# Graph attention kernel: si of the third batch by way of DRAM, warm-ups behind the first turn, W1 on ScalarE's DMA queue, the third x turned behind the first hop tile's exit

## The chip, the cores and the metric

The kernel runs on one core of one Trainium2 chip. The time is that of the device in microseconds (us) for one launch over 16 batches; lower is better.

## The reference

`x` is 16 x 512 x 256, `adj` 16 x 512 x 512, all in float32. With `X = x` and `A = adj`:

```
Xw = X @ Wv + bv
sj = Xw @ aw[:d, 0]
si = Xw @ aw[d:, 0]
e = leaky_relu(sj[:, None, :] + si[:, :, None] + ab[0], 0.2)
alpha_matrix = A * exp(e)
transition = alpha_matrix / (sum(alpha_matrix, -1) + 1e-12)
H = 0; Xk = X
for k in range(3):
    H = H + Xk @ Wk[k] + bk[k]
    Xk = transition @ Xk
out = layernorm(X + relu(H))
```

## The kernel before

Everything is written out by hand: each engine has one program, engines meet at semaphores, and the order of the instructions in the code is the order on the engine. Batches are processed one after the other and overlap: `iteration(b, ...)` of each engine holds the hops of batch `b`, the alphas and the wide features of the next batch (`n`), and narrow features, loads and turns of batches further ahead (`m`, `x`). FIRST to FIFTH are batches 0 to 4.

Each product is split in three: a value is cast to a "high" part (ScalarE, fp32r), the rest is the "low" part (VectorE or GpSimd), and TensorE adds high x high, high x low and low x high. The hops are evaluated from the inside: `g2 = X @ W2`, `g1 = (alpha @ g2) / rowsum + X @ W1` (hop 1), `h = (alpha @ g1) / rowsum + X @ W0 + bias` (hop 2), each over 4 tiles of 128 nodes.

- `turn_natural` (TensorE) transposes x of FIRST and SECOND; `turn_x` (VectorE, L728) turns the x of all later batches into `xt`, `high_x` (ScalarE, L578) and `low_x` (GpSimd, L976) split it into `xt_high` and `xt_low`.
- `features_b` (258 columns: X @ W0 and the columns sj and si) goes by `keep_xw0` (VectorE, L747, adds `bias_row`) to `xw0`. `features_a` (512 columns: X @ W2 and X @ W1) goes by `high_g2` (ScalarE) and `low_g2` (VectorE, L761, semaphore `g2_out`).
- si has to stand along the free dimension of all partitions. For the first SPREAD_BY_PE batches TensorE does that with four transposes (`spread_si`, L448) into `si_ps`. For the others VectorE turns it into `si_block` (`turn_si`), SP stores it to DRAM (`write_si`, L322) and loads it back to all partitions (`read_si`, L329) into `si_row`. `leaky` (ScalarE, L598) reads one or the other.
- `make_alpha` multiplies by the turned adjacency, `high_alpha` and `low_alpha` (GpSimd, L994) split it. `leave_hop1` (VectorE, L794, three instructions, semaphore `hop_out`) takes a hop tile out of one of three PSUM banks, and `high_g1` (ScalarE, L614) casts it.
- At the start TensorE runs `warm_up` products on zeros (L509), spreads `aw`, turns x of FIRST, adds the bias rows (`sum_bias`, L499 and L501) and then makes `first_features_b` (L406 to L408), which needs among others `folded_split` (VectorE, L930). W1 and W2 are cast by ScalarE at L693.

Where a batch's si is taken from is decided here:

```
if n.at < SPREAD_BY_PE:
    if j == 0:
        act.wait_ge(si_spread, n.at + 1)
    si = si_ps[:, :]
```

## Time and profile before

| | us |
|---|---|
| median of 3 runs | 341.3 (339.38, 341.30, 341.47) |
| the profiled execution | 340.75 |
| its span | 338.9 |
| TensorE busy | 329.7 |
| VectorE busy | 268.4 |
| ScalarE busy | 255.9 |
| GpSimd busy | 244.1 |

The span is from the first to the last instruction in the profile; the execution's own time is 1.85 us longer. In rows of the profile PE is TensorE, DVE is VectorE, ACT is ScalarE, POOL is GpSimd and SP is SyncE; `g` stands for `g1` and `g2`, `xw` for `xw0` and `xw1`, since numbers are left out of names.

### The profile page before, as it was taken

The page shows a single profiled execution, that of the slowest core. Times are in us where ns is not written, and L with a number is a line of the kernel's source. Part 1 is how long each engine was busy: PE and PEld are TensorE (multiplying, and loading weights), DVE is VectorE, ACT ScalarE, POOL GpSimd, SP SyncE. Part 2 cuts the span into 40 slices and gives each one's busy share as a digit, 9 for nine tenths or more (in the row PEclk, how much of TensorE's full clock was granted, in tenths as well). Part 3 has the DMA queues.
Part 4 walks back from the last instruction along what each step waited for, and adds up shares of the span by engine and source line. Part 5 has one row for each costly group of instructions (what it writes and reads, how often), then busy time and mean ns, then how long its engine had stood idle before and what let it go on. Part 6 is the DMA issues. An engine that isn't in the chain of part 4 may idle for free.

```text
span 338.9 us, 6862 instructions
## 1 busy us (share of the span) xinstructions
PE 329.7 (97%) x2345; PEld 308.9 (91%) x2345; DVE 268.4 (79%) x691; ACT 255.9 (76%) x604; POOL 244.1 (72%) x279
## 2 busy tenths in 40 slices
PE   8998999999999999999999999999999999999992
PEld 5897998999989899998999999899999989999991
DVE  5699888897877879787987868778897968777675
ACT  4377848878796987969698796969789695979741
POOL 4235977969787795968779596877959684777722
PEclk9999999999999999999999999999999999999998
DMA  7995829526656572766667266655526463222204
GB/s 207 262 219 122 176 74 180 138 90 156 188 125 174 143 168 86 167 168 126 159 151 179 79 163 174 127 159 150 129 66 153 126 124 95 95 64 62 64 1 124
DMA packets 85050, 45.83 MB, mean 135 GB/s; under 512 B 33299, under 2 KB 83223, under 8 KB 85016
## 3 DMA queue, kind: packets, MB, share of 16 engines
q1 hardware_dynamic: 82998, 44.09, 53.9%
q10 hardware_dynamic: 1954, 1.31, 1.3%
q8 instruction: 18, 0.29, 0.4%
q14 instruction: 16, 0.13, 0.1%
q0 software_dynamic: 64, 0.00, 0.0%
HBM read 36.97 MB, written 8.42 MB: 134 GB/s over the span
## 4 chain that ended last, share of the span: by engine, by line
PE 95%; DVE 2%; POOL 0%; issue 0%; POOLq 0%; ACT 0%; DVEq 0%
PE feat_ps L385 13%; PE feat_ps L383 13%; PE feat_ps L384 13%; PE hop_ps L463 9%; PE hop_ps L465 9%; PE hop_ps L464 9%; PE hop_ps L483 8%; PE hop_ps L480 8%; PE hop_ps L479 8%; PE feat_ps L509 1%; PE hop_ps L438 1%; DVE h L807 1%; DVE y L817 0%; DVE stats L824 0%; PE feat_ps L406 0%
## 5 line engine op out<-in xcount | busy, mean ns | idle before, releaser
L994 POOL TENSOR_TENSOR alpha_low<-expo,alpha_high 128x512 fp32r<-128x512 f32 x62 | 82.8, 1356 | 6.4 <-DVE alpha_high L774 6.4
L383 PE MATMUL feat_ps<-w_high,xt_high 128*128 128x512 f32 (+1 forms) x246 | 83.7, 340 | 0.0
L384 PE MATMUL feat_ps<-w_low,xt_high 128*128 128x512 f32 (+1 forms) x246 | 83.6, 340 | 0.0
L385 PE MATMUL feat_ps<-w_high,xt_low 128*128 128x512 f32 (+1 forms) x246 | 83.5, 340 | 0.0
L463 PE MATMUL hop_ps<-g_high,alpha_high 128*128 128x258 f32 x256 | 72.8, 284 | 1.0 <-DVE g L794 1.0
L465 PE MATMUL hop_ps<-g_high,alpha_low 128*128 128x258 f32 x256 | 72.3, 282 | 0.0
L981 POOL TENSOR_TENSOR g_low<-g,g_high 128x256 fp32r<-128x256 f32 x60 | 51.8, 863 | 27.8 <-ACT g_high L614 27.5
L464 PE MATMUL hop_ps<-g_low,alpha_high 128*128 128x256 f32 x256 | 71.8, 280 | 0.0
L483 PE MATMUL hop_ps<-g_low,alpha_high 128*128 128x256 f32 x240 | 67.1, 279 | 0.0
L480 PE MATMUL hop_ps<-g_high,alpha_low 128*128 128x256 f32 x240 | 67.1, 279 | 0.0
L479 PE MATMUL hop_ps<-g_high,alpha_high 128*128 128x256 f32 x240 | 67.0, 279 | 0.0
L619 ACT ACTIVATE squares<-y,total 128x256 f32<-128x256 f32 x60 | 30.5, 509 | 36.9 <-DVE y L817 36.2
L817 DVE SCALAR_TENSOR_TENSOR y<-h,x_res 128x256 f32<-128x256 f32 x64 | 49.0, 765 | 3.8
L385 PEld LDWEIGHTS feat_ps<-w_high,xt_low 128*128 128x128 f32 x246 | 46.3, 188 | 5.6
L383 PEld LDWEIGHTS feat_ps<-w_high,xt_high 128*128 128x128 f32 x246 | 46.3, 188 | 4.9
L384 PEld LDWEIGHTS feat_ps<-w_low,xt_high 128*128 128x128 f32 x246 | 46.3, 188 | 4.9
L761 DVE TENSOR_TENSOR g_low<-feat_ps,g_high 128x256 fp32r<-128x256 f32 x64 | 26.6, 416 | 29.4 <-ACT xw L584 27.5
L463 PEld LDWEIGHTS hop_ps<-g_high,alpha_high 128*128 128x128 f32 x256 | 48.3, 189 | 1.2 <-DVE g L794 1.2
L464 PEld LDWEIGHTS hop_ps<-g_low,alpha_high 128*128 128x128 f32 x256 | 48.6, 190 | 0.0
L465 PEld LDWEIGHTS hop_ps<-g_high,alpha_low 128*128 128x128 f32 x256 | 48.2, 188 | 0.0
L480 PEld LDWEIGHTS hop_ps<-g_high,alpha_low 128*128 128x128 f32 x240 | 45.1, 188 | 0.7
L479 PEld LDWEIGHTS hop_ps<-g_high,alpha_high 128*128 128x128 f32 x240 | 45.0, 188 | 0.6
(108 smaller groups left out, 699.6 us busy)
## 6 DMA issues: line engine op xcount, KB each, us to landing
a_blk<-in_adj_dram SPq DMA_DIRECT2D x62, 256.0 KB, 4.5
x_res<-in_x_dram SPq DMA_DIRECT2D x60, 128.0 KB, 2.5
out_dram<-y SPq DMA_DIRECT2D x60, 128.0 KB, 2.5
x_blk<-in_x_dram SPq DMA_DIRECT2D x56, 128.0 KB, 3.6
si_row<-si_nodes SPq DMA_DIRECT2D x13, 256.0 KB, 3.6
w_raw<-in_L_gnn_Wk_dram SPq DMA_DIRECT2D x3, 256.0 KB, 4.5
x_res<-in_x_dram ACTq DMA_DIRECT2D x4, 128.0 KB, 4.8
a_blk<-in_adj_dram ACTq DMA_DIRECT2D x2, 256.0 KB, 6.8
```

The costliest lines, as they stand in the source:

```text
L383: pe.matmul(ps, xh, w_high[:, dt, c0:c1], start=(dt == 0), stop=False)
L384: pe.matmul(ps, xh, w_low[:, dt, c0:c1], start=False, stop=False)
L385: mm = pe.matmul(ps, xl, w_high[:, dt, c0:c1], start=False, stop=(dt == DT - 1))
L463: pe.matmul(ps[:, 0:D + 2], ah, g2_high[:, j, :], start=(j == 0), stop=False)
L464: pe.matmul(ps[:, 0:D], ah, g2_low[:, j, :], start=False, stop=False)
L465: mm = pe.matmul(ps[:, 0:D + 2], al, g2_high[:, j, :], start=False, stop=(j == NT - 1))
L479: pe.matmul(ps, ah, g1_high[:, j, :], start=(j == 0), stop=False)
L480: pe.matmul(ps, al, g1_high[:, j, :], start=False, stop=False)
L483: mm = pe.matmul(ps, ah, g1_low[:, j, :], start=False, stop=(j == NT - 1))
L817: dve.scalar_tensor_tensor(out=y[:, b.slot, t, :], in0=h[:, t % 2, :], scalar=0.0, in1=x_res[:, b.slot, t, :], op0=ALU.max, op1=ALU.add, a ...
L981: pool.tensor_tensor(g1_low[:, t, :], g1[:, t, :], g1_high[:, t, :].bitcast(F32), ALU.subtract).then_inc(g1_split, 1)
L994: pool.tensor_tensor(alpha_low[:, n.slot, j, :], expo[:, j, :], alpha_high[:, n.slot, j, :].bitcast(F32), ALU.subtract).then_inc(alpha_spl ...
```

## The change

The start is put in another order: `sum_bias` moves into `first_features_b`, behind its first half, so that the warm-ups follow the turn of x directly; the cast of the bias moves behind the casts of W0, its low part from GpSimd to VectorE, and the copy of `bias_row` behind the casts of W1 and W2. W1 is loaded by ScalarE's DMA queue, ahead of the adjacency of FIRST, and ScalarE's half of the residual of SECOND leaves later. SPREAD_BY_PE goes from 3 to 2, so that the si of THIRD takes the way over DRAM. VectorE turns the x of THIRD behind the exit of the first hop tile of FIRST, and ScalarE casts it behind the first exponential of SECOND. In the iteration of SECOND all `high_g1` go ahead of the first `leaky`, and `make_alpha(n, 0)` goes behind two `keep_xw0`.

```
-SPREAD_BY_PE = 3
+SPREAD_BY_PE = 2
...
-            for c, k in enumerate((2, 1)):
-                sp.dma_start(w_raw[:, :, c * D:(c + 1) * D], wk_d[k]).then_inc(wa_loaded, 16)
+            sp.dma_start(w_raw[:, :, 0:D], wk_d[2]).then_inc(wa_loaded, 16)
...
                             mm.then_inc(featB_done, 1)
+                    if dt == 0:
+                        sum_bias()
...
-                    if b == SECOND:
-                        spread_si(n)
...
             turn_natural(FIRST)
-            sum_bias()
             warm_up(WARM_UPS[2])
...
             act.copy(aw_row[:, :, :].rearrange("p m e -> p (m e)"), aw_ps).then_inc(aw_kept, 1)
+            act.dma_start(w_raw[:, :, D:2 * D], wk_d[1]).then_inc(wa_loaded, 16)
...
             high_x(FIRST, 1)
-            act.wait_ge(bias_summed, 1)
-            act.copy(bias_row[:, :], bias_ps).then_inc(bias_sum_kept, 1)
+            for q in range(NQ // 2, NQ):
+                act.dma_start(x_res[q * Q:(q + 1) * Q, SECOND.slot], res_d[SECOND.at, q]).then_inc(res_loaded[SECOND.slot], 16)
...
-            high_x(THIRD, 0)
-            high_x(THIRD, 1)
...
             low_w0(1)
+            dve.wait_ge(bias_high_made, 1)
+            dve.tensor_tensor(bias_low[:, :], bias_rows[:, :], bias_high[:, :].bitcast(F32),
+                              ALU.subtract).then_inc(bias_split, 1)
             low_x(FIRST, 1)
...
-                make_alpha(n, 0)
+                if b != SECOND:
+                    make_alpha(n, 0)
                 if b == SECOND:
                     keep_xw0(FOURTH, 0)
                     keep_xw0(FOURTH, 1)
+                    make_alpha(n, 0)
...
-                if m and m != THIRD:
+                if m:
                     turn_si(m)
...
-            turn_x(THIRD, 0)
-            turn_x(THIRD, 1)
```

TensorE at the start, from the turn of the first x on, before:

```order
L438 MATMUL hop_ps<-ident,x_res 128x128 x7
L499 MATMUL hop_ps<-bias_high,ones 128x258 [waits bias_high_made]
L501 MATMUL hop_ps<-bias_low,ones 128x258 [waits bias_split]
L509 MATMUL feat_ps<-warm 128x512 [waits warm_made]
L509 MATMUL feat_ps<-warm 128x512 x2
L406 MATMUL feat_ps<-w_high,xt_high 128x258 [waits w0_split,xt_split,folded_split]
```

The same place in the changed kernel, and the end of the first half of `first_features_b`:

```order
L439 MATMUL hop_ps<-ident,x_res 128x128 x7
L510 MATMUL feat_ps<-warm 128x512 [waits warm_made]
L510 MATMUL feat_ps<-warm 128x512 x2
L405 MATMUL feat_ps<-w_high,xt_high 128x258 [waits w0_split,xt_split,folded_split]
...
L500 MATMUL hop_ps<-bias_high,ones 128x258 [waits bias_high_made]
L502 MATMUL hop_ps<-bias_low,ones 128x258 [waits bias_split]
L405 MATMUL feat_ps<-w_high,xt_high 128x258 [waits w0_split,xt_split]
```

The two bias products moved from ahead of the warm-ups to behind the first 12 feature products.

VectorE at the end of the features of SECOND and the first exit of hop 1 of FIRST, before:

```order
L747 TENSOR_TENSOR xw<-feat_ps,bias_row 128x258 [waits featB_done] x2
L728 STREAM_TRANSPOSE xt<-x_blk 128x4x4x32 [waits x_loaded0]
L728 STREAM_TRANSPOSE xt<-x_blk 128x4x4x32
L789 TENSOR_SCALAR rowsum<-hop_ps 128x1 [waits hop1_done]
L792 RECIPROCAL inv_sum<-rowsum 128x1 [waits rowsum_made]
L794 SCALAR_TENSOR_TENSOR g<-hop_ps,inv_sum,xw 128x256 [waits inv_sum_made]
```

The same place in the changed kernel:

```order
L754 TENSOR_TENSOR xw<-feat_ps,bias_row 128x258 [waits featB_done] x2
L796 TENSOR_SCALAR rowsum<-hop_ps 128x1 [waits hop1_done]
L799 RECIPROCAL inv_sum<-rowsum 128x1 [waits rowsum_made]
L801 SCALAR_TENSOR_TENSOR g<-hop_ps,inv_sum,xw 128x256 [waits inv_sum_made]
L735 STREAM_TRANSPOSE xt<-x_blk 128x4x4x32 [waits x_loaded0]
L735 STREAM_TRANSPOSE xt<-x_blk 128x4x4x32
```

The two turns of x moved behind the exit's three instructions.

ScalarE at the beginning of the iteration of SECOND, behind the squares of FIRST, before:

```order
L598 ACTIVATE expo<-si_ps,xw 128x512 [waits alpha_split,si_spread]
L604 ACTIVATE expo<-expo 128x512 [waits leaky_done]
L614 CAST g_high<-g 128x256 [waits hop_out,hop2_done]
L598 ACTIVATE expo<-si_ps,xw 128x512 [waits alpha_split]
L604 ACTIVATE expo<-expo 128x512 [waits leaky_done]
L614 CAST g_high<-g 128x256 [waits hop_out]
```

The same place in the changed kernel:

```order
L612 CAST g_high<-g 128x256 [waits hop_out,hop2_done]
L612 CAST g_high<-g 128x256 [waits hop_out] x3
L596 ACTIVATE expo<-si_row,xw 128x512 [waits alpha_split,si_loaded]
L602 ACTIVATE expo<-expo 128x512 [waits leaky_done]
L596 ACTIVATE expo<-si_row,xw 128x512 [waits alpha_split]
L602 ACTIVATE expo<-expo 128x512 [waits leaky_done]
```

The first `leaky` of THIRD now reads `si_row`, waits for its load, and has four casts of `g1` ahead of it instead of behind and between. On SP the store and the load for it come in behind the adjacency loads of the first iteration and ahead of the next x.

## Rows read from the trace of the kernel before

**Rows 1.** The page, busy time, share of the span and instructions of each engine.

```profile
PE 329.7 (97%) x2345; PEld 308.9 (91%) x2345; DVE 268.4 (79%) x691; ACT 255.9 (76%) x604; POOL 244.1 (72%) x279
```

**Rows 2.** TensorE's waits over the span: line, releaser, us in total, times, longest.

```profile
PE hop_ps L463 <- DVE g L794: 1.0, 1, 1.0
```

**Rows 3.** TensorE's order of time at the start: start, duration, instruction, count.

```profile
5.49 1.91 PE L438 MATMUL hop_ps<-ident,x_res 128*128 128x128 f32 x8
...
8.84 1.65 PE L509 MATMUL feat_ps<-warm 128*128 128x512 f32 x3
10.28 0.42 PE L406 MATMUL feat_ps<-w_high,xt_high 128*128 128x258 f32 x1
10.50 0.42 PE L407 MATMUL feat_ps<-w_low,xt_high 128*128 128x258 f32 x1
...
12.14 0.28 PE L406 MATMUL feat_ps<-w_high,xt_high 128*128 128x258 f32 x1
...
13.92 0.39 PE L418 MATMUL feat_ps<-w_high,xt_high 128*128 128x512 f32 x1
```

**Rows 4.** One stretch: busy time of each engine, then clock, DMA share, GB/s.

```profile
15.00:16.00 1.00, 1.00 (x7) 0.85 (x6) 0.99 (x2) 0.69 (x1) 0.00 (x0) 1.00 0.42 100
```

**Rows 5.** VectorE's and ScalarE's order of time at the start.

```profile
8.28 0.71 DVE L930 TENSOR_TENSOR w_low<-w_raw,w_high 128x4 fp32r<-128x4 f32 x1
...
10.90 1.14 ACT L693 CAST w_high<-w_raw 128x512 fp32r<-128x512 f32 x2 [1.58 <-DMA w_raw<-in_L_gnn_Wk_dram]
```

**Rows 6.** Landing times: `w_raw`, then `a_blk` and SECOND's `x_res` on ScalarE's queue.

```profile
DMA to landing us min/median/max: 4.0/4.5/7.0
...
DMA to landing us min/median/max: 6.4/6.8/7.1
...
DMA to landing us min/median/max: 6.8/7.2/7.6
```

**Rows 7.** VectorE's and TensorE's order of time at the first exit.

```profile
27.56 1.30 DVE L728 STREAM_TRANSPOSE xt<-x_blk 128x512 f32<-128x512 f32 x2
...
29.13 0.48 DVE L794 SCALAR_TENSOR_TENSOR g<-hop_ps,inv_sum,xw 128x256 f32<-128x256 f32 x1
...
29.67 0.39 PE L463 MATMUL hop_ps<-g_high,alpha_high 128*128 128x258 f32 x1 [0.98 <-DVE g L794]
```

**Rows 8.** A stretch (PE, PEld, DVE, ACT, POOL busy), then VectorE's and TensorE's order.

```profile
28.29:39.10 10.81, 9.83 (x60) 8.53 (x59) 9.38 (x24) 10.74 (x25) 8.85 (x9) 1.00 0.68 145
...
37.02 0.97 DVE L761 TENSOR_TENSOR g_low<-feat_ps,g_high 128x256 fp32r<-128x256 f32 x2 [0.85 <-ACT xw L584]
...
38.20 0.28 PE L383 MATMUL feat_ps<-w_high,xt_high 128*128 128x258 f32 x1
```

**Rows 9.** Iteration of SECOND: order of time of VectorE, TensorE, ScalarE and GpSimd.

```profile
45.70 0.42 DVE L747 TENSOR_TENSOR xw<-feat_ps,bias_row 128x258 f32<-128x258 f32 x1
...
48.18 0.60 PE L448 MATMUL si_ps<-ident,xw 128*128 128x128 f32 x4
48.54 0.37 PE L463 MATMUL hop_ps<-g_high,alpha_high 128*128 128x258 f32 x1
...
48.82 0.69 ACT L598 ACTIVATE expo<-si_ps,xw 128x512 f32<-128x512 f32 x1 [2.40 <-PE si_ps L448]
...
55.94 3.00 POOL L976 TENSOR_TENSOR xt_low<-xt,xt_high 128x512 fp32r<-128x512 f32 x2 [0.82 <-ACT xt_high L578]
...
62.67 4.19 POOL L994 TENSOR_TENSOR alpha_low<-expo,alpha_high 128x512 fp32r<-128x512 f32 x3
...
61.71 0.28 PE L383 MATMUL feat_ps<-w_high,xt_high 128*128 128x258 f32 x1
...
69.53 0.28 PE L463 MATMUL hop_ps<-g_high,alpha_high 128*128 128x258 f32 x1
```

**Rows 10.** Landing times of the output stores, then of the loads of `si_row`.

```profile
DMA to landing us min/median/max: 1.7/2.4/3.9
...
DMA to landing us min/median/max: 3.1/3.6/4.0
```

More of the change, by code:

```diff
@@ L629, in iteration @@
             def iteration(b, n=None, x=None, last=None):
+                if b == SECOND:
+                    for t in range(NT):
+                        high_g1(b, t)
                 if n:
@@ L632, in iteration @@
                     exponential(n, 0)
-                high_g1(b, 0)
+                if b == FIRST:
+                    high_x(THIRD, 0)
+                    high_x(THIRD, 1)
+                if b != SECOND:
+                    high_g1(b, 0)
                 if n:
@@ L636, in iteration @@
                     exponential(n, 1)
-                high_g1(b, 1)
+                if b != SECOND:
+                    high_g1(b, 1)
                 if n:
                     leaky(n, 2)
-                high_g1(b, 2)
+                if b != SECOND:
+                    high_g1(b, 2)
                 if n:
@@ L643, in iteration @@
                     leaky(n, 3)
-                high_g1(b, 3)
+                if b != SECOND:
+                    high_g1(b, 3)
                 if n:
@@ L673, in _ @@
             act.copy(aw_row[:, :, :].rearrange("p m e -> p (m e)"), aw_ps).then_inc(aw_kept, 1)
+            act.dma_start(w_raw[:, :, D:2 * D], wk_d[1]).then_inc(wa_loaded, 16)
             for q in range(NQ // 2, NQ):
                 act.dma_start(a_blk[q * Q:(q + 1) * Q, FIRST.slot], a_d[FIRST.at, q]).then_inc(a_loaded[FIRST.slot], 16)
-            for q in range(NQ // 2, NQ):
-                act.dma_start(x_res[q * Q:(q + 1) * Q, SECOND.slot], res_d[SECOND.at, q]).then_inc(res_loaded[SECOND.slot], 16)
             high_x(FIRST, 0)
-            act.wait_ge(bk_loaded, 16)
-            act.wait_ge(ab_loaded, 16)
-            act.wait_ge(bias_dot_made, 1)
-            act.copy(bias_high[:, :], bias_rows[:, :]).then_inc(bias_high_made, 1)
             act.wait_ge(w0_loaded, 16)
@@ L687, in _ @@
             act.copy(w_high[:, 1, WA:WA + D], w_raw[:, 1, WA:WA + D]).then_inc(w0_high_made[1], 1)
+            act.wait_ge(bk_loaded, 16)
+            act.wait_ge(ab_loaded, 16)
+            act.wait_ge(bias_dot_made, 1)
+            act.copy(bias_high[:, :], bias_rows[:, :]).then_inc(bias_high_made, 1)
             high_x(FIRST, 1)
-            act.wait_ge(bias_summed, 1)
-            act.copy(bias_row[:, :], bias_ps).then_inc(bias_sum_kept, 1)
+            for q in range(NQ // 2, NQ):
+                act.dma_start(x_res[q * Q:(q + 1) * Q, SECOND.slot], res_d[SECOND.at, q]).then_inc(res_loaded[SECOND.slot], 16)
             act.wait_ge(wa_loaded, 2 * 16)
@@ L693, in _ @@
                 act.copy(w_high[:, dt, 0:WA], w_raw[:, dt, 0:WA]).then_inc(wa_high_made, 1)
+            act.wait_ge(bias_summed, 1)
+            act.copy(bias_row[:, :], bias_ps).then_inc(bias_sum_kept, 1)
             leaky(FIRST, 0)
@@ L836, in iteration @@
                     if b == FIRST and t == 0:
+                        turn_x(THIRD, 0)
+                        turn_x(THIRD, 1)
                         turn_adj(n, 0)
@@ L847, in iteration @@
                     return
-                make_alpha(n, 0)
+                if b != SECOND:
+                    make_alpha(n, 0)
                 if b == SECOND:
@@ L1066, in _ @@
             pool.memset(var_eps[:, :], VAR_EPS)
-            pool.wait_ge(bias_high_made, 1)
-            pool.tensor_tensor(bias_low[:, :], bias_rows[:, :], bias_high[:, :].bitcast(F32),
-                               ALU.subtract).then_inc(bias_split, 1)
             pool.wait_ge(w0_high_made[0], 1)
```

## The prediction

> **What bounds the kernel now.** I read the busy shares first, then what TensorE waited for, then the order of time around each edit. TensorE is busy 329.7 of 338.9 us [rows 1]. Apart from the first operand, its longest wait is 1.0 us for `g`, once [rows 2]; after 29.67 us nothing stops it until the tail. So another engine's time counts only where it becomes late for TensorE, and each edit is worth what it does to TensorE's queue in the first three iterations. The profiled execution took 340.75 us, 1.85 us more than its span, and lies 0.55 us under the median of 341.3.
>
> **Start.** TensorE turns x from 5.49 us, makes the two bias products, three warm-ups from 8.84 us, and the first real product at 10.28 us. Real products of 258 columns start 0.22 us apart there (1.2 GHz); from the tenth, at 12.14, the remaining 15 take until 13.92, 0.119 us each (2.4 GHz) [rows 3]. The clock column reads 1.00 all along [rows 4, 8], so the spacing is the better witness: the clock rose near 12.1, with TensorE busy without a gap since 8.84.
>
> After the change the warm-ups start when the turn ends, near 7.3 (8 transposes, 1.91 us from 5.49, less the tail that overlaps the next). Three of them take 1.44 us (8.84 to 10.28) and end at 8.7. The first product then needs `folded_split`, VectorE's L930, done at 8.28 + 0.71 = 8.99 [rows 5]; ScalarE's casts ahead of it lose the bias cast, so it is not later. I take 9.05: 1.23 us earlier than 10.28, with a gap of 0.3 us before it. The bias products come back as two of 258 columns, 0.43 us, after the first 12 products: 9.05 + 12 x 0.215 + 0.43 = 12.06. If the clock rises at 12.1 as before, the other 12 take 1.42 us and end at 13.48, where before the wide products began at 13.92 [rows 3]: **-0.45 us**. With a low clock throughout the gain would be 1.23 - 0.43 = 0.8; with a high one throughout, 0.2 (the warm-ups of before would have ended by 9.5).
>
> The bias split, now on VectorE, and the later `xt_low` behind it are needed by TensorE at 12.06 and ready by 10.8: 8.99, plus two short subtractions of at most 0.71 each and one `xt_low` like it, is still 11.1 [rows 5]. Without that cover each 0.1 us would be paid in full.
>
> **W1 on ScalarE's queue.** ScalarE stood 1.58 us until 10.90 for W1 [rows 5], and TensorE did not wait for what follows from it. Now W1 is issued at about 4.6. Bounds: 4.0 us, the fastest of the W transfers, and 7.1 us, the slowest 256 KB block on ScalarE's queue [rows 6], so it lands between 8.6 and 11.7. From the landing T two casts (1.14) and the bias row (0.37) end at T + 1.5, and four `keep_xw0` take 1.43 more, against si's transposes at about 14.17 (0.69 behind 13.48): no cost up to T = 11.2, 0.45 at 11.7. I take 10, since it is alone at the head of that queue: **0**. Its issue lies in time in which ScalarE waited for the turn anyway. The second half of SECOND's residual leaves at about 9.0 instead of 5.5. The old ones took 6.8 to 7.6 us [rows 6], which would give 15.8 to 17.1 against a need near 16.7; as the transfers' share falls to 0.42 at 15 us [rows 4] I take it as in time, with 0.4 us as the bound.
>
> **The third x.** VectorE's L728 stands ahead of the exit L794 at 29.13, and TensorE starts its next product at 29.67, after 0.98 us idle [rows 7]. Its four transposes of si ahead of that last 0.60 us, so they began at 28.09; where nothing is in the way the next product starts 0.36 us after the first of them (48.18 and 48.54 in [rows 9]). With the exit first (rowsum, reciprocal and `g`, 0.83 us), it is done at 28.4 and TensorE goes on at 28.45: 1.22 us earlier. What is late next is ScalarE. It was busy 10.74 of the 10.81 us from 28.29 to 39.10 [rows 8], beginning with the casts of the third x. The same casts stay in that chain, but it now begins with `leaky`, which may start 0.64 us after the transposes do (48.18 to 48.82 in the next iteration [rows 9]), at 28.73: 0.44 us later, while TensorE is 1.22 earlier. TensorE needs from it `g2_high`, then VectorE's L761 (the first of two from 37.02, done near 37.45), against the feature tile at 38.20 [rows 8]. Now it is done near 37.9, and the tile, ready at 36.98, starts at 37.95: **-0.25 us** is left of 1.22. GpSimd starts `xt_low` some 1.6 us later, but its alphas ended 2.4 us ahead of their need.
>
> **The third si.** Removed: four transposes in TensorE's queue, 48.18 to 48.54, and the 0.09 us by which the product behind them is longer than its 0.28 elsewhere [rows 9]: **-0.44 us**. Added: a small turn on VectorE (0.21), a 2 KB store and a 256 KB load on SP, in series. `leaky(THIRD, 0)` began at 48.82 [rows 9]. Now (in times of before, as the start's shift moves all alike): VectorE's last `keep_xw0` started at 45.70 [rows 9] and ended at 46.04; ScalarE's chain above makes it 0.3 later and the turn ends at 46.6. The store: output stores landed after 1.7 (least), 2.4 (median) and 3.9 us [rows 10]; I take 2.2, as SP's queue is empty there. The load: 3.1, 3.6, 4.0 us [rows 10]; I take 3.1, which was that of the load at 61.23 with the queue just drained. So `leaky` may start at S = 46.6 + 2.2 + 3.1 = **51.9**, between 51.4 and 54.6.
>
> When is that too late? From `leaky` at 48.82 to the end of both `xt_low` of FIFTH (55.94 + 3.00) took 10.1 us, of which four `g1` casts of 0.3 us now go ahead: 8.9. So S + 8.9 against the second group of `features_b(FIFTH, 0)` at 61.71 - 0.69 = 61.0. GpSimd then needs 7.9 us for the alphas (58.94 to 62.67 + 4.19), S + 16.8 against the last source of `hop1(THIRD, 0)`, 69.53 - 0.69 = 68.8 [rows 9]. Both turn critical at S near **52.0**, and from there each us of S is a us of time. At 51.9 the cost is 0, with 0.1 us in hand.
>
> Queued behind it: SP stands in the two waits from about 46.6 to 49, ahead of the next x (turned at 61.8, 8 us after it can land) and of the residual, needed an iteration later: **0**. VectorE's `make_alpha(THIRD, 0)` waits for the exponential at S + 1.3 = 53.2, with two turns of x (1.3) and `keep_xw0(FOURTH, 2)` behind, which TensorE needs near 56.5: 0.9 us in hand.
>
> The Trainium skill, "DMA: Bandwidth & Descriptors", section "Anatomy of one DMA", puts about 2.0 us of fixed time on every DMA, most of it the receipt of the write, longest for HBM. An estimate by that page gives 4.0 us and 0.6 for the bytes of the load, against my 5.3; the sum would be the same.
>
> **Sum.** -0.45 + 0 - 0.25 - 0.44 = -1.14 us: 340.75 becomes 339.6, and the median 341.3 becomes 340.2. I forecast **339.9 us**.
>
> **Rivals.**
> (A) *The si trip is late.* At S = 54.6 the cost is 2.6 us and the sum +1.5: 342.2 from the profiled time, 342.8 from the median, slower than before. Any cost begins at S = 52.0, a net loss at 53.1. For it: only 0.1 us in hand, and the medians of both transfers lie above what I took. Against: no other transfer is in SP's queue then. Chance 0.25, mostly with a cost of 0.5 to 1.5 us (340.4 to 341.4).
> (B) *The clock rises earlier.* Full products now stand right behind the turn, where two bias products of 3 rows and a gap stood. If the 14 products up to 12.06 in my start took 0.119 us instead of 0.215, 1.35 us would come back: 338.5. Against: the gap before 9.05 is new, and a later rise is as possible. Chance 0.2.
> The Trainium skill, "TensorE: Matmul & The Clock Gate", "Part 4: PE-mode transpose", says that transposes do not count as activity for the clock as products do. By that rule the place of the warm-ups behind them matters, and the time is that of this rival.
> (C) *TensorE's lead is lost* behind ScalarE and VectorE, and W1 lands late: the change gives only the transposes: 340.3 to 340.9. Chance 0.1.
> My own case, within 0.6 us of 339.9, has 0.45.
>
> **How the numbers follow.** The range runs from B (338.5, and 338.3 if reckoned from the profiled time alone) to A's far end, less its last tenth: 338.3 to 342.4. Measurements of this kernel can tell about 1% (3.4 us) from no change; the runs of before alone span 2.1 us. Faster than 337.9 needs B with everything else at its best: 0.05. Slower than 344.7 needs S beyond 56: 0.03. Within 1%: 0.92.
>
> **What would show it.** The first real product near 9.05 us and the first wide one near 13.5; no idle time of TensorE for `g` near 28, and instead a wait of the first feature tile of THIRD for `g2_out` (about 0.9 us); `leaky(THIRD, 0)` 5.3 us after the turn of si; the second `xt_low` of FIFTH ending just ahead of TensorE's need. I am wrong if a new wait of over 0.5 us stands on `features_b(FIFTH, 0)` or `hop1(THIRD, 0)`, or if the clock rises at another time.

## The result, and the profile after

| | before | after |
|---|---|---|
| median, us | 341.38 (339.16 to 341.97, 22 runs) | 343.34 (341.39 to 344.89, 22 runs) |
| ratio to before, 95% interval | | 1.0059 [1.0042, 1.0075] |
| profiled execution, us | 340.75 | 343.38 |
| its span, us | 338.9 | 341.6 |

The changed kernel is slower by 0.6%. It is less than the 1% that I had called the limit for this kernel, but with 22 runs each the interval lies wholly above 1. The forecast was 339.9 us, in a range of 338.3 to 342.4: the time lies above the range and on the other side of before. The profiled execution of the changed kernel lies on its median, that of before 0.6 us under; so the spans differ by 2.7 us (341.6 against 338.9) where the medians differ by 1.96. The 2.7 can be followed step by step. One execution of w1_early_on_act below, 346.88 us, was in a slower state of the chip and is left out of that kernel's figures.

TensorE works as long as before [rows 1]; the difference is waiting.

```profile
PE 329.5 (96%) x2341; PEld 307.6 (90%) x2341; DVE 268.9 (79%) x693; ACT 256.3 (75%) x604; POOL 242.8 (71%) x278
```

TensorE's waits over the span, as in [rows 2]: line, releaser, us in total, times, longest.

```profile
PE feat_ps L419 <- DVE xw L754: 2.1, 1, 2.1
...
PE feat_ps L405 <- DVE w_low L941: 1.1, 1, 1.1
PE feat_ps L382 <- DVE g_low L768: 0.7, 1, 0.7
```

The 1.0 us for `g` is gone as forecast, and 0.7 for `g_low` stands in its place, as forecast too. New and not forecast are the waits at L419 and L405. The larger, 2.1 us, stands ahead of the first wide product. The chain that ended last says where it comes from (start, duration, what):

```profile
4.58 8.85 DMA w_raw<-in_L_gnn_Wk_dram
...
13.46 1.14 ACT w_high L700 x2
14.59 0.28 ACT bias_row L702
...
14.90 0.44 DVE xw L754
...
15.38 0.51 PE feat_ps L419
```

For 8.85 us the whole kernel hangs on one transfer: W1, issued on ScalarE's queue at 4.58. Behind it stand the two casts, then the copy of `bias_row`, which the change had put behind them, then the first `keep_xw0`, then TensorE. The wait shows at the first wide product, one step ahead of the transposes of si that I had named, but the chain is as costed: si's transposes start at 16.38, 2.92 us behind W1, where I had 1.5 + 1.43. Only T was wrong, 13.46 where I took 10 and allowed 11.7.

The order of time of TensorE at the start, answering to [rows 3], shows the gain and how it went:

```profile
7.05 1.44 PE L510 MATMUL feat_ps<-warm 128*128 128x512 f32 x3
9.58 0.39 PE L405 MATMUL feat_ps<-w_high,xt_high 128*128 128x258 f32 x1 [1.10 <-DVE w_low L941]
9.81 0.28 PE L406 MATMUL feat_ps<-w_low,xt_high 128*128 128x258 f32 x1
9.93 0.28 PE L407 MATMUL feat_ps<-w_high,xt_low 128*128 128x258 f32 x1
...
13.04 0.28 PE L407 MATMUL feat_ps<-w_high,xt_low 128*128 128x258 f32 x1
15.38 0.51 PE L419 MATMUL feat_ps<-w_high,xt_high 128*128 128x512 f32 x1 [2.06 <-DVE xw L754]
```

The products stand 0.12 us apart from the second one on (2.4 GHz), where before the first nine had started 0.22 apart. The narrow products are over at 13.32 instead of 13.9, though the first came late, and then TensorE stands until 15.38, 1.46 later than the 13.92 of before. The transposes of si for SECOND start at 16.38 (14.61 before): the kernel is 1.77 us behind here and adds 0.9 in the next 60 us.

### The profile page after: what moved, and what is told of

Its sections match the earlier page's. It is cut to its first block, busy times and chain, and to the rows that moved or that the text cites. A ratio compares the mean times of both kernels' runs of the same rounds, so it can differ in the third digit from the quotient of the medians.

```text
span 341.6 us, 6858 instructions
## 1 busy us (share of the span) xinstructions
PE 329.5 (96%) x2341; PEld 307.6 (90%) x2341; DVE 268.9 (79%) x693; ACT 256.3 (75%) x604; POOL 242.8 (71%) x278
## 4 chain that ended last, share of the span: by engine, by line
PE 80%; DVE 9%; DMA 4%; ACT 3%; issue 1%; POOL 1%; POOLq 0%; DVEq 0%
PE feat_ps L384 11%; PE feat_ps L382 11%; PE feat_ps L383 11%; PE hop_ps L464 8%; PE hop_ps L466 8%; PE hop_ps L465 8%; PE hop_ps L484 7%; PE hop_ps L481 7%; PE hop_ps L480 7%; DMA w_raw<-in_L_gnn_Wk_dram 3%; DVE y L824 2%; DVE h L814 1%; DMA si_row<-si_nodes 1%; DVE xw L754 1%; DVE at L743 1%
## 5 line engine op out<-in xcount | busy, mean ns | idle before, releaser
L824 DVE SCALAR_TENSOR_TENSOR y<-h,x_res 128x256 f32<-128x256 f32 x64 | 50.5, 789 | 3.8
L988 POOL TENSOR_TENSOR xt_low<-xt,xt_high 128x512 fp32r<-128x512 f32 x28 | 39.7, 1438 | 13.7 <-ACT xt_high L576 13.7
L464 PEld LDWEIGHTS hop_ps<-g_high,alpha_high 128*128 128x128 f32 x256 | 48.3, 189 | 0.5 <-DVE g L801 0.4
```

Of the source, the lines that this page charges most:

```text
L464: pe.matmul(ps[:, 0:D + 2], ah, g2_high[:, j, :], start=(j == 0), stop=False)
L824: dve.scalar_tensor_tensor(out=y[:, b.slot, t, :], in0=h[:, t % 2, :], scalar=0.0, in1=x_res[:, b.slot, t, :], op0=ALU.max, op1=ALU.add, a ...
```

## The third x and the third si after the change

VectorE and TensorE at the first exit, answering to [rows 7], then at the first feature tile of THIRD, answering to [rows 8]:

```profile
29.79 0.48 DVE L801 SCALAR_TENSOR_TENSOR g<-hop_ps,inv_sum,xw 128x256 f32<-128x256 f32 x1
30.19 1.29 DVE L735 STREAM_TRANSPOSE xt<-x_blk 128x512 f32<-128x512 f32 x2
...
39.36 0.97 DVE L768 TENSOR_TENSOR g_low<-feat_ps,g_high 128x256 fp32r<-128x256 f32 x2 [0.61 <-ACT xw L582]
...
39.84 0.39 PE L382 MATMUL feat_ps<-w_high,xt_high 128*128 128x258 f32 x1 [0.67 <-DVE g_low L768]
```

The exit now stands ahead of the turns, and TensorE passes it without a wait. At 39.84 it stands idle for 0.67 until `g_low`: ScalarE's chain, which was just in time before, is now the later one.

The way of si over DRAM (VectorE, SP, ScalarE), answering to the start of [rows 9]. SPq and ACTq are the issues of a transfer.

```profile
48.72 0.21 DVE L762 STREAM_TRANSPOSE si_block<-xw 128x32 f32<-128x32 f32 x1
...
48.96 0.62 SPq L322 DMA_DIRECT2D si_nodes<-si_block  x1
50.65 0.35 SPq L329 DMA_DIRECT2D si_row<-si_nodes  x1
...
53.94 0.48 DVE L801 SCALAR_TENSOR_TENSOR g<-hop_ps,inv_sum,xw 128x256 f32<-128x256 f32 x1
...
54.45 0.41 ACT L612 CAST g_high<-g 128x256 fp32r<-128x256 f32 x1 [0.97 <-DVE g L801]
54.81 0.72 ACT L596 ACTIVATE expo<-si_row,xw 128x512 f32<-128x512 f32 x1
```

The load at 50.65 landed after:

```profile
DMA to landing us min/median/max: 4.1/4.1/4.1
```

So si was there at 54.75. But the fourth of the casts that the change puts ahead of `leaky(THIRD, 0)` waited for VectorE's fourth exit, and ended at the same moment. `leaky` began at 54.81. Taking off the 1.73 us by which this part of the program is late (`hop1(SECOND, 0)` starts at 47.05 instead of 45.32), S is 53.1 in times of before, against 51.9 forecast and the 52.0 from which it costs. Half of the 1.2 us comes ahead of the trip: the turn of si ended at 48.93, 47.2 in times of before, where I had 46.6.

TensorE pays for it in small sums that only its weight loads show (PEld; each waits for the operand that the product behind it needs):

```profile
58.61 0.19 PEld L382 LDWEIGHTS feat_ps<-w_high,xt_high 128*128 128x128 f32 x1 [0.45 <-DVE xw L754]
...
63.16 0.19 PEld L382 LDWEIGHTS feat_ps<-w_high,xt_high 128*128 128x128 f32 x1 [0.30 <-DVE g_low L768]
63.74 0.19 PEld L382 LDWEIGHTS feat_ps<-w_high,xt_high 128*128 128x128 f32 x1 [0.16 <-POOL xt_low L988]
...
75.30 0.19 PEld L464 LDWEIGHTS hop_ps<-g_high,alpha_high 128*128 128x128 f32 x1 [0.39 <-DVE g L801]
```

Before, no weight load waited between 36 and 84 us. GpSimd shows the chain behind the third row:

```profile
61.15 2.54 POOL L988 TENSOR_TENSOR xt_low<-xt,xt_high 128x512 fp32r<-128x512 f32 x2 [5.47 <-ACT xt_high L576]
...
67.40 4.18 POOL L1006 TENSOR_TENSOR alpha_low<-expo,alpha_high 128x512 fp32r<-128x512 f32 x3
```

`xt_low` ends at 63.69, 8.88 us after `leaky` (8.9 forecast), and the alphas at 71.58, 16.77 after it (16.8 forecast), 0.09 ahead of the product that needs them at 71.67. A measure that is free of the start is the distance from the transposes of si for SECOND (TensorE, 16.38) to the first wide feature product of FOURTH (76.83): **60.45 us against 59.59 before**. The third x and the third si together thus cost 0.86 in the trace. I call it the distance below.

## The experiments

All eleven compute the whole reference. Ratios are to the kernel before, measured in the same sitting, with 95% intervals. The last three columns are of the one profiled execution.

| kernel | median (range), us | ratio | profiled, us | si of SECOND at | distance |
|---|---|---|---|---|---|
| w1_on_sp | 340.55 (340.03 to 341.33) | 0.9971 [0.9958, 0.9983] | 340.63 | 13.58 | 60.44 |
| w1_moved_alone | 342.97 (342.5 to 344.3) | 1.0057 [1.0031, 1.0082] | 344.19 | 18.03 | 59.60 |
| w1_alone_on_act_queue | 343.44 (341.79 to 343.98) | 1.0067 [1.0043, 1.0091] | 341.79 | 14.91 | 60.44 |
| w1_early_on_act | 342.07 (339.9 to 344.72) | 1.0032 [0.9999, 1.0066] | 344.49 | 17.55 | 60.38 |
| start_alone | 339.54 (339.13 to 340.91) | 0.9957 [0.9932, 0.9982] | 339.65 | 13.54 | 59.59 |
| third_x_alone | 340.99 (339.57 to 341.79) | 0.9993 [0.9971, 1.0014] | 341.01 | 14.96 | 59.55 |
| start_and_third_x | 339.58 (339.08 to 340.4) | 0.9963 [0.9942, 0.9984] | 339.86 | 13.80 | 59.59 |
| third_si_alone | 341.82 (339.58 to 342.7) | 1.0022 [0.9997, 1.0047] | 341.81 | 15.41 | 59.92 |
| si_by_pe_again | 342.93 (340.5 to 343.89) | 1.0017 [0.9992, 1.0041] | 342.35 | 16.24 | 59.54 |
| g1_casts_first | 342.96 (341.54 to 344.71) | 1.0048 [1.0025, 1.007] | 341.74 | 15.06 | 60.16 |
| fourth_cast_behind | 340.6 (339.87 to 343.03) | 0.9998 [0.9972, 1.0024] | 340.85 | 13.83 | 60.51 |

The last two columns account for the whole span: in each of these traces, and in those of before (14.61 and 59.59) and of the changed kernel (16.38 and 60.45), the span is their sum and another 264.65 to 264.78 us. So all that these edits do happens in the start and in the distance.

A trace speaks for its own execution. Four of them lie far from their kernel's median: w1_moved_alone 1.2 us above it, w1_early_on_act 2.4 above, w1_alone_on_act_queue 1.65 below (the fastest execution of that kernel) and g1_casts_first 1.2 below. All four have W1 on ScalarE's queue.

**w1_on_sp: the changed kernel with W1 back on SP's queue.**

```
-            sp.dma_start(w_raw[:, :, 0:D], wk_d[2]).then_inc(wa_loaded, 16)
+            for c, k in enumerate((2, 1)):
+                sp.dma_start(w_raw[:, :, c * D:(c + 1) * D], wk_d[k]).then_inc(wa_loaded, 16)
...
-            act.dma_start(w_raw[:, :, D:2 * D], wk_d[1]).then_inc(wa_loaded, 16)
```

> The changed kernel with W1 back on SP's queue, behind W2; everything else of the change stays. Theory 1 (W1 starves on ScalarE's queue: it landed at 13.46 us, and the 2.06 us wait of the first wide product comes from it): W1 lands near 11, the first wide product starts within 0.3 us of the end of the second half of the first features, and the time falls by 1.5 to 2.0 us against the changed kernel, to about 341.5. Theory 2 (the transfers of the start are late as a whole in this order, whichever queue W1 is on): W1 lands near 13 again and the time stays near 343.3.

340.55 us: this one line turns a slower kernel into a faster one. ScalarE and TensorE at the start:

```profile
8.44 0.36 PE L406 MATMUL feat_ps<-w_high,xt_high 128*128 128x258 f32 x1 [0.29 <-DVE w_low L941]
...
10.66 1.14 ACT L700 CAST w_high<-w_raw 128x512 fp32r<-128x512 f32 x2 [1.84 <-DMA w_raw<-in_L_gnn_Wk_dram]
...
12.58 0.50 PE L420 MATMUL feat_ps<-w_high,xt_high 128*128 128x512 f32 x1 [0.42 <-DVE xw L754]
```

W1 is there 2.80 us earlier (10.66 for 13.46), the transposes of si start 2.80 us earlier (13.58 for 16.38), and the span is 2.8 us shorter (338.8 for 341.6). The medians, from different sittings, differ by 2.79. Even here TensorE waits 0.42 us for what follows from W1, so with this start the last harmless landing is 10.24, not the 11.2 of my threshold: a start that comes out faster than reckoned moves the threshold with it.

**w1_moved_alone: the kernel before, with W1 issued by ScalarE behind the copy of `aw_row`.**

```
-            for c, k in enumerate((2, 1)):
-                sp.dma_start(w_raw[:, :, c * D:(c + 1) * D], wk_d[k]).then_inc(wa_loaded, 16)
+            sp.dma_start(w_raw[:, :, 0:D], wk_d[2]).then_inc(wa_loaded, 16)
...
+            act.dma_start(w_raw[:, :, D:2 * D], wk_d[1]).then_inc(wa_loaded, 16)
             for q in range(NQ // 2, NQ):
                 act.dma_start(a_blk[q * Q:(q + 1) * Q, FIRST.slot], a_d[FIRST.at, q]).then_inc(a_loaded[FIRST.slot], 16)
```

> The kernel before with one edit: W1 is issued by ScalarE's queue behind the copy of aw_row, as in the change. Theory 1: W1 lands near 13.5 instead of 10.9, the first wide product waits for keep_xw0, and the time is 1.2 to 1.8 us above the kernel before. Theory 2: no difference from before.

Slower by 0.57%, so the move is costly by itself, as expected. The trace shows another mechanism than the one expected, but it is of an execution 1.2 us above the median. W1 landed at 12.21, after 7.6 us, and TensorE did not wait for what follows from it. Ahead of that, ScalarE had five issues in a row, since here the residual of SECOND is still issued before the first cast:

```profile
6.77 2.05 ACTq L677 DMA_DIRECT2D x_res<-in_x_dram  x2
...
8.86 0.59 ACT L577 CAST xt_high<-hop_ps 128x512 fp32r<-128x512 f32 x1 [3.70 <-issue]
...
9.80 0.58 PE L498 MATMUL hop_ps<-bias_high,ones 3*128 3x258 f32 x1 [2.36 <-ACT bias_high L682]
```

The last two issues took 2.05 us, and the first cast began 2.3 us later than in the changed kernel (6.58). TensorE stood 2.36 us, and its narrow products were slow until 16.9. In the changed kernel the residual's issues stand behind the casts, so this is not its mechanism. Nor does it need W1's move: in third_si_alone, whose start is that of before, the same two issues took 1.97 us in place of 1.03, the first cast began at 7.49, and TensorE stood 1.03 us for the cast of the bias.

```profile
5.49 1.97 ACTq L682 DMA_DIRECT2D x_res<-in_x_dram  x2
```

So what W1's move costs by itself in a usual execution is open; its sum, 0.57%, is measured.

**w1_alone_on_act_queue: the changed kernel, with ScalarE's half of the first adjacency issued by SP.** W1 is then alone on ScalarE's queue until the residual.

```
-            load_a(FIRST, range(NQ // 2))
+            load_a(FIRST)
...
-            for q in range(NQ // 2, NQ):
-                act.dma_start(a_blk[q * Q:(q + 1) * Q, FIRST.slot], a_d[FIRST.at, q]).then_inc(a_loaded[FIRST.slot], 16)
```

> The changed kernel with ScalarE's half of the first adjacency moved to SP's queue behind SP's own half, so that nothing of ScalarE's queue competes with W1 for 3 us after its issue. If W1's 8.8 us come from the adjacency that shares ScalarE's queue with it: it lands near 9 and the time falls to 341. If they come from the backlog of SP's queue: it lands at 12 or later and the time stays near 343.3 (the adjacency may then be late too).

No gain by the medians (1.0067). In the trace, the fastest of its executions, W1 took 7.4 us, and ScalarE's casts waited:

```profile
11.98 1.14 ACT L698 CAST w_high<-w_raw 128x512 fp32r<-128x512 f32 x2 [3.10 <-DMA w_raw<-in_L_gnn_Wk_dram]
```

g1_casts_first below has the adjacency behind W1 again, and there W1 took 7.5 us. What stands behind W1 on its own queue is therefore not what makes it slow. The DMA queues from 6 to 9 us (packets, MB, share of 16 engines; q1 is SP's queue, q10 ScalarE's) say more. Before:

```profile
q1 hardware_dynamic: 674, 0.54, 69.8%
q10 hardware_dynamic: 434, 0.22, 27.3%
```

The changed kernel:

```profile
q1 hardware_dynamic: 1198, 0.72, 100.5%
q10 hardware_dynamic: 74, 0.08, 11.9%
```

This experiment:

```profile
q1 hardware_dynamic: 1036, 0.60, 78.9%
q10 hardware_dynamic: 53, 0.05, 5.8%
```

W1 is 0.26 MB. In these 3 us SP's queue moved 0.72 MB in the changed kernel and ScalarE's 0.08. The Trainium skill, "DMA: Bandwidth & Descriptors", section "Queues, rings and completion order", says that each DMA engine takes turns between the queues that have work, a packet at a time. Turn for turn, the two queues would have had shares of one order here, as long as both had packets ready at each engine; the trace has nine to one, and does not agree, unless W1's packets were not ready, which it does not show. From 9 to 12 us, when SP's transfers thin out (0.33 MB), ScalarE's queue moves 0.41. The times of the packets of both queues together are 97% of the engines' span before, 112% in the changed kernel and 85% here, where W1 still took 7.4 us; so it is not shown either that the engines had no room for it. Why ScalarE's queue is served so little until then no run shows.

**w1_early_on_act: the changed kernel with W1 issued at 2.2 us, right behind `bv`.**

```
             act.dma_start(bv_sb[:, :, :], bv.rearrange("(o h e) -> o h e", o=1, h=1)).then_inc(bv_loaded, 16)
+            act.dma_start(w_raw[:, :, D:2 * D], wk_d[1]).then_inc(wa_loaded, 16)
...
-            act.dma_start(w_raw[:, :, D:2 * D], wk_d[1]).then_inc(wa_loaded, 16)
```

> The changed kernel with W1 still on ScalarE's queue but issued at about 2.2 us, behind bv and ahead of the copy of aw_row, instead of 4.6. If W1 is late because it is issued when SP's queue has its backlog in front: it lands by about 8, the wait of the first wide product goes and the time is 340.5 or less. If ScalarE's queue is served late whatever the time: it lands at 10.5 or later and the time stays above 341.5. The loads of wv and W0 on SP's queue may land later, up to 1 us, since W1 shares the engines with them; then the first product is late by as much.

W1 was there early: ScalarE casts it at 10.29 without a wait. But in this trace, of an execution 2.4 us above the median, what is needed first came late. VectorE and ScalarE:

```profile
7.01 0.43 DVE L935 CUSTOM_DVE_ANT_0 scratch<-wv_sb,aw_row 128x256 f32<-128x256 f32 x1 [2.11 <-DMA wv_sb<-in_L_gnn_Wv_dram]
...
8.79 0.41 ACT L687 CAST w_high<-w_raw 128x256 fp32r<-128x256 f32 x1 [1.61 <-DMA w_raw<-in_L_gnn_Wk_dram]
...
13.82 0.38 ACT L702 COPY bias_row<-hop_ps 128x258 f32<-128x258 f32 x1 [2.40 <-PE hop_ps L502]
```

Wv came 1.2 us later than before (the dots start at 7.01, not 5.80) and W0 held its cast until 8.79. TensorE's first half then ran slowly, so the bias products were late and `bias_row` waited 2.40 us. The runs scatter over 4.8 us: five of eleven took 339.9 to 340.7, as w1_on_sp does, and the others 342.1 to 344.7. An early issue on the other queue took W1's wait away, but here two other loads, Wv and W0, landed late; how often that happens one trace does not tell.

**start_alone: the kernel before, with only the order of the start changed, W1 on SP.** It is the changed kernel less W1's move, the third x and the third si.

```
+                    if dt == 0:
+                        sum_bias()
...
             turn_natural(FIRST)
-            sum_bias()
             warm_up(WARM_UPS[2])
```

> The kernel before with only the order of the start changed: warm-ups directly behind the turn of x, the bias products behind the first 12 real products, the bias casts and the copy of bias_row later, ScalarE's half of SECOND's residual later; W1 stays on SP's queue. If the parts add up: 339.6 to 339.8, 0.5% faster than before, and the real products run at the high clock from 8.6 to 10.1 us on instead of 12.1. If the third x and the start only pay together: 340.3 or more.

339.54 us, the fastest kernel of all with start_and_third_x: -1.68 by the medians of this sitting and -1.5 by the ratio; the traces have -1.1 (13.54 for 14.61). My forecast for this step was -0.45. TensorE:

```profile
7.05 1.63 PE L511 MATMUL feat_ps<-warm 128*128 128x512 f32 x3
8.48 0.52 PE L406 MATMUL feat_ps<-w_high,xt_high 128*128 128x258 f32 x1
...
10.08 0.39 PE L407 MATMUL feat_ps<-w_low,xt_high 128*128 128x258 f32 x1
10.30 0.29 PE L408 MATMUL feat_ps<-w_high,xt_low 128*128 128x258 f32 x1
...
12.84 0.40 PE L420 MATMUL feat_ps<-w_high,xt_high 128*128 128x512 f32 x1
```

Two causes are to be seen. The first product starts at 8.48, not at the 9.05 that I took, with no gap; and the spacing falls from 0.22 to 0.12 at 10.30, not at 12.1.

**third_x_alone: the kernel before, with only the third x moved.**

```
                     if b == FIRST and t == 0:
+                        turn_x(THIRD, 0)
+                        turn_x(THIRD, 1)
                         turn_adj(n, 0)
...
+                if b == FIRST:
+                    high_x(THIRD, 0)
+                    high_x(THIRD, 1)
```

> The kernel before with only the third x moved behind the first exit (VectorE's turns, ScalarE's casts behind the first exponential). The prediction's step: 0.98 us of idle time before the last tile of hop 1 goes, and 0.7 us or so comes back as a wait of the first feature tile of THIRD for g_low: 0.25 us faster than before, 341.1. Rival from the traces of the changed kernel: 0.05 us, the wait takes all of it.

0.9993, no difference. The distance is 59.55 for 59.59. Counted from start to start, the product behind the four transposes comes 0.42 us after them instead of 1.58, a gain of 1.16; the feature tile below starts 1.05 us after the product ahead of it instead of 0.12, and the next one 0.23 after it, a loss of 1.04:

```profile
38.40 0.39 PE L383 MATMUL feat_ps<-w_high,xt_high 128*128 128x258 f32 x1 [0.68 <-DVE g_low L762]
```

**start_and_third_x: the changed kernel with W1 on SP and si of THIRD by TensorE.**

```
-SPREAD_BY_PE = 2
+SPREAD_BY_PE = 3
...
+                    if b == SECOND:
+                        spread_si(n)
```

> The changed kernel with W1 on SP's queue and the third-si part undone: what stays is the order of the start and the third x. If the parts add up (W1 on ScalarE's queue +2.8 by the run without it, the third-si part +0.9 by its landmarks): 0.9 us faster than the changed kernel with W1 on SP's queue (340.55), so about 339.6, and 1.7 us faster than before. If the third-si part costs nothing because something else waits anyway: 340.5.

339.58 us, equal to start_alone: what is good in the change is all in the start. Both beat the kernel before and the changed one.

**third_si_alone: the kernel before, with only the third si over DRAM and the orders that go with it.** The diff is the inverse of the third-si part of the one above, with the four `high_g1` ahead of `leaky` and `make_alpha(n, 0)` behind two `keep_xw0`.

> The kernel before with only the third-si part (si of THIRD by DRAM, four g1 casts ahead of leaky, make_alpha(THIRD, 0) behind two keep_xw0). If the late leaky costs what the landmarks say (1.35 us against 0.44 saved): 0.9 us slower than before, 342.2, with waits on the features of FIFTH and in the first hop tile of THIRD. If the part is worth its removed transposes: 340.8.

1.0022, with 1 just inside the interval; the distance is 0.33 longer than before though the transposes (0.44) are gone, so the wait for si costs some 0.8 in this trace. Here the load landed at 52.6 (3.7 us from 48.89), and the fourth cast, at 52.95, was the later one.

**si_by_pe_again: the changed kernel with the whole third-si part undone.** The diff is that of start_and_third_x, without W1, and the two orders are those of before.

> The changed kernel with the whole third-si part undone (transposes on TensorE, casts of g1 between the leakys, make_alpha first). Theory 1 (the late leaky of THIRD costs 1.3 us in two waits, the features of FIFTH and the first hop tile of THIRD, against 0.44 us of transposes): 0.9 us faster than the changed kernel, about 342.4, and the distance between si's place and the first hop of THIRD is back to 20.3 us. Rival (the part is worth the 0.44 us that it removes): 0.4 us slower than the changed kernel, 343.8.

The distance is 59.54, so this part costs 0.91 us net and, with the 0.44 of the transposes that it saves, 1.35 gross. The time tells less: 342.93, hardly below the changed kernel where 0.9 was expected, with W1 again at 13.32 and a spread of 3.4 us over its runs.

**g1_casts_first: the same, but the casts and `make_alpha` keep the changed order.**

```
-SPREAD_BY_PE = 2
+SPREAD_BY_PE = 3
...
-                if m:
+                if m and m != THIRD:
                     turn_si(m)
```

> The changed kernel with si of THIRD by TensorE's transposes again, but with the four casts of g1 still ahead of the first leaky of THIRD, and make_alpha as in the change. In the changed kernel the fourth cast ended at 54.76 and si landed at 54.75, so either could set the start of leaky. If the casts set it too: leaky starts at the same distance from the hop as in the changed kernel and the time is that of the changed kernel plus the transposes, 343.3 to 343.8. If only si's trip did: leaky starts 1 us or more earlier and the time is near that of the kernel with the part undone, 342.4.

No trip over DRAM is left, and the distance is still 60.16, 0.62 longer than with the old order. The median, 342.96, lies between the two cases expected and cannot tell them apart; the trace can. ScalarE:

```profile
53.32 0.68 ACT L598 ACTIVATE expo<-si_ps,xw 128x512 f32<-128x512 f32 x1
```

`leaky(THIRD, 0)` begins 38.26 us after the transposes of si for SECOND; in the changed kernel it was 38.43, and before 34.21. The four casts alone thus make `leaky` as late as the trip does. They do not cost as much: 0.62 of the 1.35 us. The other 0.73 come with the trip: without the four transposes TensorE comes 0.44 us earlier to the same chain and waits it off, at the features of FIFTH (the second and third rows of weight loads above, which have no wait in this trace), and the chain itself is a little later.

**fourth_cast_behind: w1_on_sp with the fourth cast behind the first `leaky` and exponential.**

```
-                    for t in range(NT):
+                    for t in range(NT - 1):
                         high_g1(b, t)
...
+                if b == SECOND:
+                    high_g1(b, NT - 1)
```

> The changed kernel with W1 on SP's queue, and the fourth cast of g1 behind the first leaky and exponential of THIRD instead of ahead of them. In the changed kernel the fourth cast and si's landing ended within 0.01 us of each other. If si's trip binds as much as the cast: leaky starts where it did, and the time stays at 340.5 within 0.2. If only the cast bound: leaky starts up to 0.8 us earlier and the time falls by that.

No gain: 340.6 us and a distance of 60.51. With the cast away, the load is what ends last:

```profile
52.01 0.73 ACT L597 ACTIVATE expo<-si_row,xw 128x512 f32<-128x512 f32 x1 [0.97 <-DMA si_row<-si_nodes]
```

`leaky` comes 38.18 us after the transposes, against 38.37 in w1_on_sp. The load took 3.8 us here, 3.6 in w1_on_sp (landed at 51.43, half a microsecond ahead of `leaky`) and 4.1 in the changed kernel. Cast and load end within 0.5 us of each other, so removing either one alone gives little or nothing.

## Why the prediction was wrong, step by step

**The parts.** Taken by the ratios, start_alone (-0.43%), third_x_alone (-0.07%) and third_si_alone (+0.22%) add to -0.28%, and w1_on_sp, which has all three, measured -0.29%. So the parts hardly act on each other, as far as intervals of 0.2% either way can tell, and what is left to the changed kernel's +0.59% is W1: +0.88%, or 3.0 us.

**W1 on ScalarE's queue** is the step that failed: "I take 10, since it is alone at the head of that queue: 0", with an upper bound of 11.7. It landed at 13.46, and the charge was 2.8 us (w1_on_sp, in median, span and start alike). My bound was the slowest adjacency block of before on the same queue, 7.1 us [rows 6]; the transfer took 8.8. That row held beside the loads of before on SP's queue; the change altered these too, as everything behind W1 on SP moved up by 0.7 us (the adjacency is issued at 3.85 instead of 4.52), and from 6 to 9 us SP's queue moved 0.72 MB instead of 0.54. That this is what held W1 back is likely and not shown. I had read the head of a queue as first in line at the DMA engines, which it was not here: of the 0.26 MB at the head of ScalarE's queue at most 0.08 had moved by 9 us. The chance that I gave to W1 landing late (in C, 0.1, as something that eats a gain) was also too small and its price too low: it turned the sign. Rival A, the only one on the slower side, was another mechanism.

**Start.** -0.45 forecast, -1.5 to -1.7 measured without W1's delay, -1.1 in the traces. The sign was right, both terms too small. First, `folded_split` was done at 8.31 where I had 8.99. It began at 8.02 instead of 8.28, and I had taken 0.71 us for VectorE's L930 [rows 5]; the same operation takes, in start_alone,

```profile
8.02 0.29 DVE L931 TENSOR_TENSOR w_low<-w_raw,w_high 128x4 fp32r<-128x4 f32 x1
```

and 0.15 in the changed kernel. Second, the clock: my rival B (chance 0.2) is what happened. The products reached their 0.12 us spacing at 10.3 in start_alone, 8.6 in w1_on_sp and 9.8 in the changed kernel, against 12.0 before. The Trainium skill's rule on transposes ("TensorE: Matmul & The Clock Gate", "Part 4: PE-mode transpose"), which I had put beside that rival, would fit an earlier rise, but no run here varies the transposes alone, and the high clock of third_si_alone at 10.3 with the old order (below) speaks against reading much into it. In the changed kernel this gain is there and is swallowed: TensorE, done early, waits 2.06 us for W1. A better start made W1's lateness cost more.

In the changed kernel the first product was itself late, at 9.58: Wv landed after 4.4 us (the dots start at 6.42, not 5.80), the fourth dot took 0.90 us instead of 0.43, and `folded_split` came at 9.5. It had no effect on the time, since the wait for W1 ended later.

**Third x.** -0.25 forecast, -0.04 by the distance and -0.17 by the medians, in an interval that holds 0. The mechanism was right in each part: no wait for `g`, and one for `g_low` at the first tile of THIRD (0.97 expected from start to start, 1.05 measured). The size was not: each end missed by about 0.1 us against me, TensorE going on at 28.5 for 28.45 and the tile starting at 38.05 for 37.95 (third_x_alone, less the 0.35 by which it is late), and the tile's second product lost another 0.1.

**Third si.** The 0.44 of the transposes was right by itself. The cost of the late `leaky`, forecast 0, was 1.35 in the distance (0.8 alone): it is what rival A prices, within the 0.5 to 1.5 us that it named, though the trip is only one of its two causes. The chains behind `leaky` were sized rightly (8.88 for 8.9, 16.77 for 16.8). What was wrong is S, 53.1 for 51.9. The turn of si was done 0.6 us later than I took (47.2 for 46.6, in times of before). The store was quicker than I took (issued at 48.96 and landed by 50.65, 1.7 for 2.2), the load slower (4.1 for 3.1), although SP's queue was as empty as I had said. And one line I did not reckon: the fourth cast ahead of `leaky` needs the last exit, which alone gives S = 52.9 (14.61 and the 38.26 us of g1_casts_first). I had counted the casts by their 0.3 us each and not by what they wait for; g1_casts_first shows that this is enough for almost the whole delay of `leaky`, and for 0.62 of the 1.35 us. The 0.9 us in hand that I had for `keep_xw0(FOURTH, 2)` was also used up: the weight load at 58.61 waits 0.45 for it.

The Trainium skill, "DMA: Bandwidth & Descriptors", section "Anatomy of one DMA", put about 2.0 us of fixed time on each transfer; the estimate by it was 4.6 us for the pair. The trace has 5.8 us, 1.7 for the store of 2 KB, under that figure, and 4.1 for the load, which is over it by more than its bytes. The section describes transfers issued through GpSimd; these two went by SyncE. S by the page would have been 51.2, further off than mine.

**Sum.** In the traces, -1.0 for the start (13.58 in w1_on_sp for 14.61), +2.8 for W1 and +0.86 for the distance give +2.6 us; the spans differ by 2.7. By the ratios the parts give -1.5, -0.2, +0.8 and +3.0, +2.0 in all; but the 3.0 was found as the rest of that sum, so this one is no check. With W1 on SP's queue the change gained 0.29%, 1.0 us, against my 1.14. That nearness is luck: the start gave three times what I had, and the third si cost where I had a gain.

**What stays open.** Why ScalarE's queue is served so little while SP's has a backlog; what makes the clock rise early in one start and late in another; and W1's landing in the many runs without a trace. It was 8.8, 8.7, 7.5, 7.4 and 7.6 us in the five profiled executions that issue it at 4.6, and kernels with W1 on ScalarE's queue scatter by 3.5 us (changed) and 3.4 (si_by_pe_again), where w1_on_sp scatters by 1.3, though before does by 2.8, and fourth_cast_behind, with W1 on SP's queue too, by 3.2; that W1's landing makes the scatter is not shown.

## What to carry to other kernels

A landing time is a row of a queue in one state of its neighbours. As a rule of caution, which no run here tests: bound a moved load by the slowest transfer of any queue in that stretch, plus the bytes that stand ahead on the other queue, and ask what it costs if it lands there, above all when another part of the change makes TensorE arrive earlier. When instructions are placed ahead of a critical one, count what each waits for, not only how long it takes. And where a change has several parts, time each alone: here one part was worth 1.5 us, and another took it all back.

## What the runs showed of the hardware

- A 256 KB load at the head of ScalarE's queue, with 0.72 MB moving on SP's in 3 us, from 6 to 9 us, got 0.08 MB moved in that time and took 8.8 us. In three other kernels the same issue took 7.4 to 7.6 us, with and without a load behind it. The same load on SP's queue, behind Wv, W0 and W2, took 6.8 (w1_on_sp).
- Issuing a transfer holds ScalarE itself, and for how long varies: the same two issues of the residual took 1.03 us before, 1.97 in third_si_alone with the same start, 2.05 in w1_moved_alone, and 0.97 in all (0.32 and 0.65) in the changed kernel, where they come later. The reason is not shown.
- A VectorE operation of 4 columns took 0.71 us before, 0.29 in start_alone and 0.15 in the changed kernel. In the first two a GpSimd operation on 256 or so columns ran beside it and ended with it, at 8.96 and 8.30 against 8.99 and 8.31.
- TensorE's clock at the start is not the same in like kernels. In the eight kernels with the warm-ups right behind the turn and W1 issued at its later places, the products reached the spacing of 2.4 GHz at 8.6 to 10.3 us; in w1_early_on_act, after a wait of 1.46 us for the first operand, only behind 16.5. With the bias products ahead of the warm-ups it was 12.0 (before), 12.7 (third_x_alone) and 16.9 (w1_moved_alone, after a stop of 2.36 us). In third_si_alone, with the start of before, the products stood 0.12 us apart at 10.3 and 0.22 apart from 10.8, with TensorE busy since 9.23 (it had waited 1.03 us ahead of 8.43 and 0.43 ahead of 9.23), and 0.12 apart for good from 14.2. The granted clock (third number from the end of a row) shows this fall:

```profile
10.00:11.00 1.00, 1.00 (x8) 0.91 (x7) 1.00 (x3) 0.81 (x3) 0.00 (x0) 0.90 1.08 321
11.00:12.00 1.00, 1.00 (x7) 1.00 (x6) 0.56 (x1) 0.36 (x1) 0.56 (x1) 0.50 1.14 367
```

So part of third_si_alone's later start (15.41 for 14.61) is the clock, and one trace of a start proves little. The column does not always tell: before, it reads 1.00 from 8 to 12 us, where the products stood 0.22 apart, and in w1_moved_alone 1.00 from 8 to 17. The spacing is the better witness.
